# Cross-attention and two local-attention layers on eight cores: a running maximum per query tile, the subtractions on VectorE, the identity loaded first

### What is the reference?

```python
def reference(x, ctx, ...):                      # x: 1 x 1024 x 128, ctx: 1 x 6404 x 128, all float32
    h = layernorm(x)
    q = h @ Wq.T + bq;  k = ctx @ Wk.T;  v = ctx @ Wv.T + bv
    probs = softmax(q @ k.T / sqrt(128))         # one head over all 6404 keys
    x = x + (probs @ v) @ Wo.T + bo
    y = layernorm(x)
    for l in range(2):                           # windowed attention: 8 heads of 64, window 64
        hs = shift_token(y)
        q, k, v = split(hs @ wqkv[l])
        q, k = rotary(l2norm(q) * q_scale[l], l2norm(k) * k_scale[l])
        y = y + local_attention(q, k, v) @ wo[l]
        g = layernorm(shift_token(y)) * ln_g[l] + ln_b[l]
        a, b = split(g @ w1[l] + b1[l])
        y = y + (a * gelu(b)) @ w2[l] + b2[l]
    return x + y
```

### What does the change do?

The running maximum: VectorE keeps one 128x512 maximum in `top`, and takes each group of four tiles into it as it arrives, with a tensor_tensor max; the fill of the 51st tile with a lowest value goes. The ten subtractions of tile 0 that GpSimd made go to VectorE, where all subtractions now stand between the maxima in a new order. The identity is the first load of ScalarE's queue, bq the third, with its product in an instruction group of its own after the first transpose. BUSY_FIRST is the number of filler matmuls at four places before the first scores. The turn of tile 1's maximum stands after the fifth instead of the third group of weigh(0), its spread after the seventh instead of the fifth. The table of times of the local attention (STEP_AT, of which four rows are shown) has new numbers, its fillers new places, and the two groups of heads change places in it.

```diff
@@ -34,67 +34,67 @@
 STEP_AT = dict(
...
-    scores0=(19.08, 33.19, 72.03, 68.75),
-    scores1=(20.19, 34.83, 72.72, 70.39),
+    scores1=(19.08, 32.73, 68.88, 69.56),
+    scores0=(20.19, 34.37, 68.19, 71.20),
...
@@ -114,25 +114,23 @@
 WHEN.update({(step, g, 1): at for step in GROUP_AT for g, at in GROUP_AT[step].items()})
 ORDER = sorted(WHEN, key=WHEN.get)
 QUERY1_AFTER = 2
-BUSY_FIRST = [6, 4, 1, 3]
+BUSY_FIRST = [8, 2, 0, 0]
 BUSY_AT = {('turn_q', 0, 0): 2,
            ('proj_x', 0, 1): 2,
-           ('scores0', 0, 0): 3,
-           ('turn_p0', 0, 0): 4,
-           ('weigh0', 0, 0): 3,
-           ('turn_k', 0, 1): 6,
-           ('turn_o1', 0, 0): 2,
-           ('turn_p0', 0, 1): 5,
-           ('turn_p1', 0, 1): 3,
-           ('turn_o1', 0, 1): 2,
-           ('proj_o', 0, 1): 2,
-           ('turn_f', 0, 1): 4,
-           ('feed', 0, 0): 2,
-           ('proj_k', 1, 0): 3,
-           ('turn_q', 1, 1): 16,
-           ('turn_p1', 1, 1): 3,
-           ('turn_p0', 1, 0): 2,
-           ('turn_p1', 1, 0): 3,
+           ('scores1', 0, 0): 3,
+           ('weigh1', 0, 0): 3,
+           ('turn_q', 0, 1): 5,
+           ('scores1', 0, 1): 3,
+           ('turn_p1', 0, 1): 4,
+           ('turn_p0', 0, 1): 3,
+           ('shift', 0, 1): 2,
+           ('turn_f', 0, 0): 5,
+           ('turn_f', 0, 1): 2,
+           ('feed', 0, 1): 2,
+           ('turn_y', 1, 1): 1,
+           ('turn_q', 1, 0): 17,
+           ('turn_p1', 1, 0): 2,
+           ('turn_p0', 1, 0): 3,
            ('shift', 1, 1): 2,
            ('turn_f', 1, 1): 7,
            ('turn_f', 1, 0): 2,
@@ -194,7 +192,6 @@
...
     EPS = 1e-5
-    LOWEST = -3e38
@@ -224,13 +221,7 @@
...
-    MAX_OF = [(0, 4), (4, 8), (8, 12), (12, 13)]
-    MAX_AFTER = {last - 1: i for i, (first, last) in enumerate(MAX_OF)}
-
-
-    SUB0_DVE = [4, 7, 10]
-    SUB0_POOL = [g for g in range(NG) if g not in SUB0_DVE]
-    EXP0_AFTER = {6: 0, 8: 1, 9: 2, 11: 3, 12: 4}
+    EXP0_AFTER = {7: 0, 8: 1, 9: 2, 11: 3, 12: 4}
     SUB1_EARLY, EXP1_EARLY = LATE_SUB, LATE_EXP
@@ -293,7 +284,7 @@
...
         qT = sb("qT", [P, NT, P])
-        top = sb("top", [P, NT, len(MAX_OF), P])
+        top = sb("top", [P, NT, G, P])
         nm = sb("nm", [P, NT])
@@ -369,7 +360,7 @@
...
         ld_qkv, ld_g, ld_mask, ld_wo, ld_f = (sem(s) for s in ("ld_qkv", "ld_g", "ld_mask", "ld_wo", "ld_f"))
-        half_set, ones_set, low_set = sem("half_set"), sem("ones_set"), sem("low_set")
+        half_set, ones_set = sem("half_set"), sem("ones_set")
         dve_link, pool_link = sem("dve_link"), sem("pool_link")
@@ -378,7 +369,7 @@
...
             sem(s) for s in ("top_ready", "top_turned", "nm_ready", "nm_spread", "negm_ready"))
-        sub0_dve, sub0_pool, sub1_ready = sem("sub0_dve"), sem("sub0_pool"), sem("sub1_ready")
+        sub_ready = [sem(f"sub_ready{j}") for j in range(2)]
         exp_ready = [sem(f"exp_ready{j}") for j in range(2)]
@@ -496,7 +487,7 @@
...
                 pe.wait_ge(top_ready, j + 1)
-                for i in range(len(MAX_OF)):
+                for i in range(G):
                     m = pe.transpose(psum[:, 4, i * P:(i + 1) * P], top[:, j, i, :], ident)
@@ -522,15 +513,16 @@
...
             pe.wait_ge(ld_wq, 16)
-            pe.wait_ge(ld_bq, 16)
-            pe.matmul(psum[:, 4, 0:D], w4[:, 0, :], w4[:, 1, :], start=True, stop=True)
-            pe.matmul(psum[:, 4, D:D + 1], w4[:, 1, :], bqc[:, :], start=True, stop=True).then_inc(pre_pe, 1)
+            pe.matmul(psum[:, 4, 0:D], w4[:, 0, :], w4[:, 1, :], start=True, stop=True).then_inc(pre_pe, 1)
             keep_busy(BUSY_FIRST[1], psum[:, 0, :])
...
                     keep_busy(BUSY_FIRST[2], psum[:, 0, :])
+                if t == 0:
+                    pe.wait_ge(ld_bq, 16)
+                    pe.matmul(psum[:, 3, 0:1], w4[:, 1, :], bqc[:, :], start=True, stop=True).then_inc(pre_pe, 1)
                 pe.wait_ge(x_moved, t + 1)
@@ -558,17 +550,17 @@
...
                     pe.wait_ge(bvr_ready, 1)
-                    pe.wait_ge(pre_act, 2)
+                    pe.wait_ge(pre_act, 3)
                     pe.matmul(psum[:, 6, D:2 * D], w4[:, 2, :], woT, start=True, stop=True)
                     pe.matmul(psum[:, 6, 2 * D:3 * D], bvr[:, :], woT, start=True, stop=True).then_inc(pre_pe, 1)
-            pe.wait_ge(pre_act, 3)
+            pe.wait_ge(pre_act, 4)
             pe.wait_ge(bias_made, 1)
...
                 m = weigh(0, g)
-                if g == 2:
+                if g == 4:
                     turn_top(1)
-                if g == 4:
+                if g == 6:
                     pe.wait_ge(negm_ready, 1)
@@ -779,9 +771,9 @@
...
+            act.dma_start(ident, mats[:, 0, :]).then_inc(ld_m, 16)
+            act.dma_start(w4[:, 0, :], Wq).then_inc(ld_wq, 16)
             act.dma_start(bqc[:, :], bq.rearrange("(p a) -> p a", a=1)).then_inc(ld_bq, 16)
-            act.dma_start(w4[:, 0, :], Wq).then_inc(ld_wq, 16)
-            act.dma_start(ident, mats[:, 0, :]).then_inc(ld_m, 16)
@@ -791,17 +783,11 @@
...
                 if has_tail(g):
-                    act.wait_ge(low_set, 1)
                     m = act.copy(S[j][0:TAIL, KT, :], b[0:TAIL, n * P:(n + 1) * P])
...
             def expo(j, g):
-                if j == 1:
-                    act.wait_ge(sub1_ready, g + 1)
-                elif g in SUB0_DVE:
-                    act.wait_ge(sub0_dve, SUB0_DVE.index(g) + 1)
-                else:
-                    act.wait_ge(sub0_pool, SUB0_POOL.index(g) + 1)
+                act.wait_ge(sub_ready[j], g + 1)
                 n = len(tiles_of(g))
@@ -817,11 +803,15 @@
...
             act.wait_ge(pre_pe, 1)
-            act.copy(pre[:, D:2 * D + 1], psum[:, 4, 0:D + 1]).then_inc(pre_act, 1)
+            act.copy(wqk, psum[:, 4, 0:D]).then_inc(pre_act, 1)
...
                 act.copy(xT[:, t, :], psum[:, 6 - t, 0:P]).then_inc(x_moved, 1)
+                if t == 0:
+                    act.wait_ge(pre_pe, 2)
+                    act.copy(bqk, psum[:, 3, 0:1]).then_inc(pre_act, 1)
+                    act.wait_ge(pre_act, 2)
                 act.wait_ge(q_made, t + 1)
@@ -833,26 +823,22 @@
...
                 if g == 3:
-                    act.wait_ge(pre_pe, 2)
+                    act.wait_ge(pre_pe, 3)
                     act.copy(woT, psum[:, 6, 0:D]).then_inc(pre_act, 1)
...
                 if g == 8:
-                    act.wait_ge(pre_pe, 3)
+                    act.wait_ge(pre_pe, 4)
                     act.copy(wvo[:, :], psum[:, 6, D:2 * D]).then_inc(pre_act, 1)
...
             done = max(EXP0_AFTER.values()) + 1
-            for g in range(done, 9):
+            for g in range(done, 8):
                 expo(0, g)
             move_negm(1)
-            expo(0, 9)
-            expo(0, 10)
-            expo(1, 0)
-            expo(0, 11)
-            expo(1, 1)
-            expo(0, 12)
-            for g in range(2, EXP1_EARLY):
+            for g in range(8, NG):
+                expo(0, g)
+            for g in range(EXP1_EARLY):
                 expo(1, g)
@@ -975,16 +961,6 @@
...
-            pool.wait_ge(negm_ready, 1)
-            for g in SUB0_POOL:
-                n = len(tiles_of(g))
-                s = S0[:, g * G:g * G + n, :]
-                m = pool.tensor_tensor(s, s, negm[:, 0, :].unsqueeze(1).broadcast_to([P, n, P]), ALU.add)
-                if has_tail(g):
-                    s = S0[0:TAIL, KT, :]
-                    m = pool.tensor_tensor(s, s, negm[0:TAIL, 0, :], ALU.add)
-                m.then_inc(sub0_pool, 1)
-
             pool.wait_ge(ld_mask, 32)
@@ -1062,9 +1038,6 @@
...
             link(dve.memset(mid[B2_ROW:B2_ROW + 1, :, NBLK - 1, :], 1.0))
-            for j in range(NT):
-                m = dve.memset(S[j][:, KT, :], LOWEST)
-            m.then_inc(low_set, 1)
@@ -1072,19 +1045,24 @@
...
-            def highest(j, i):
-
-                first, end = MAX_OF[i]
-                dve.wait_ge(scores_moved, j * NG + end)
-                ts = slice(first * G, min(end * G, KT + 1))
-                return dve.tensor_reduce(top[:, j, i, :], S[j][:, ts, :].rearrange("p t r -> p r t"), AX_X, ALU.max)
+            def highest(j, g):
+
+                dve.wait_ge(scores_moved, j * NG + g + 1)
+                n = len(tiles_of(g))
+                b = S[j][:, 0:G, :] if g == 1 else top[:, j, 0:n, :]
+                m = dve.tensor_tensor(top[:, j, 0:n, :], b, S[j][:, g * G:g * G + n, :], ALU.max)
+                if has_tail(g):
+                    m = dve.tensor_tensor(top[0:TAIL, j, n, :], top[0:TAIL, j, n, :], S[j][0:TAIL, KT, :], ALU.max)
+                    m.then_inc(top_ready, 1)
+                else:
+                    link(m)
...
                 dve.wait_ge(top_turned, j + 1)
-                dve.tensor_reduce(nm[:, j:j + 1], psum[:, 4, 0:len(MAX_OF) * P], AX_X, ALU.max, negate=True)\
+                dve.tensor_reduce(nm[:, j:j + 1], psum[:, 4, 0:G * P], AX_X, ALU.max, negate=True)\
```

(112 more changed lines are left out.)

### What does the profiler show before the change?

How to read it: one execution, slowest core, us unless ns; L and a number is a source line. 1 busy time by engine, 2 the same in 40 slices (tenths; PEclk the granted TensorE clock), 3 DMA queues, 4 the chain that set the end, 5 groups by cost and what they waited for, 6 DMA issues and landing times.

```text
span 174.6 us, 2814 instructions; the slowest of 8 cores (164.8 to 174.6 us)
## 1 busy us (share of the span) xinstructions
PE 152.5 (87%) x1049; PEld 130.2 (75%) x1049; DVE 95.9 (55%) x194; ACT 77.1 (44%) x201; POOL 44.4 (25%) x57
## 2 busy tenths in 40 slices
PE   0398999898279999999698989999969979999984
PEld 0398999897269999878457778884656668898883
DVE  4020498699994952396469523436995621031434
ACT  3014555479503970322862492247604594302062
POOL 1110000089995000075054100203746100000100
PEclk9999988898779989999999999999995555555899
DMA  5898799246872000000000000000000000000000
GB/s 70 225 298 271 217 258 283 77 114 251 235 248 41 13 0 2 4 0 2 0 0 4 0 0 4 0 0 0 0 6 0 0 2 0 4 0 0 0 0 19
DMA packets 14869, 11.54 MB, mean 66 GB/s; under 512 B 3640, under 2 KB 13192, under 8 KB 14856
## 3 DMA queue, kind: packets, MB, share of 16 engines
q1 hardware_dynamic: 14424, 11.24, 22.8%
q10 hardware_dynamic: 432, 0.13, 0.3%
HBM read 11.29 MB, written 0.08 MB: 65 GB/s over the span
## 4 chain that ended last, share of the span: by engine, by line
PE 61%; DVE 22%; ACT 7%; DMA 3%; issue 3%; POOL 2%; ACTq 0%; DVEq 0%
PE psum L515 12%; PE psum L480 11%; DVE top L1080 9%; PE psum L490 7%; ACT prob L912 6%; PE psum L702 4%; PE psum L729 3%; PE psum L757 3%; DMA mat<-in_mats_dram 3%; DVE S L1091 3%; PE psum L614 3%; PE psum L664 3%; PE psum L708 2%; PE psum L768 2%; PE psum L654 2%
## 5 line engine op out<-in xcount | busy, mean ns | idle before, releaser
L480 PE MATMUL psum<-mat 128*128 128x128 f32 x188 | 31.1, 315 | 9.3 <-DMA mat<-in_mats_dram 7.1
L480 PEld LDWEIGHTS psum<-mat 128*128 128x128 f32 x188 | 27.1, 220 | 11.3 <-DMA mat<-in_mats_dram 7.1
L515 PEld LDWEIGHTS psum<-vals,S 128*128 128x128 f32 x200 | 25.9, 209 | 5.7 <-issue 5.5
L515 PE MATMUL psum<-vals,S 128*128 128x129 f32 x200 | 26.6, 294 | 3.8 <-issue 3.8
L1080 DVE TENSOR_REDUCE top<-S 128x128 f32<-128x2048 f32 (+1 forms) x8 | 23.2, 2930 | 10.6 <-ACT S L792 10.6
L490 PE MATMUL psum<-qT,keyT 128*128 128x128 f32 x200 | 25.8, 292 | 0.0
L490 PEld LDWEIGHTS psum<-qT,keyT 128*128 128x128 f32 x200 | 25.0, 207 | 0.3 <-issue 0.3
L792 ACT COPY S<-psum 128x512 f32<-128x512 f32 (+1 forms) x26 | 14.8, 569 | 11.4 <-PE psum L490 11.1
L982 POOL TENSOR_TENSOR S<-S,negm 128x512 f32<-128x512 f32 (+1 forms) x10 | 13.4, 1373 | 25.3 <-ACT negm L815 25.3
L912 ACT ACTIVATE prob<-psum,nb,rinv 128x192 f32<-128x192 f32 (+2 forms) x32 | 14.5, 463 | 8.1 <-DVE nb L1222 8.1
L1028 POOL TENSOR_TENSOR rinv<-ss,minus_half 128x8 f32<-128x8 f32 x8 | 13.1, 1641 | 9.5 <-DVE ss L1166 9.4
(11 more groups left out here) (138 smaller groups left out, 206.8 us busy)
## 6 DMA issues: line engine op xcount, KB each, us to landing
vals<-in_ctx_dram SPq DMA_DIRECT2D x5, 640.0 KB, 11.1
keyT<-in_ctx_keys_dram SPq DMA_DIRECT2D x4, 512.0 KB, 9.4
wqkv_sb<-in_L_ffn_wqkv_dram SPq DMA_DIRECT2D x1, 1536.0 KB, 17.9
w_sb<-in_L_ffn_w_dram SPq DMA_DIRECT2D x1, 682.0 KB
keyT<-in_ctx_keys_dram SPq DMA_DIRECT2D x1, 642.0 KB, 11.8
keyT<-in_ctx_keys_dram SPq DMA_DIRECT2D x2, 256.0 KB, 6.0
rotl<-in_rot_tab_dram SPq DMA_DIRECT2D x2, 256.0 KB, 6.1
wo_sb<-in_L_ffn_wo_dram SPq DMA_DIRECT2D x1, 512.0 KB, 17.9
```

Of the source, the lines that this page charges most:

```text
L480: pe.matmul(into[:, 0:P], ident, ident, start=True, stop=True)
L515: m = pe.matmul(o, S[j][:, t, :], vals[:, t, 0:D + 1], start=t == 0, stop=False)
```

### How long did it take before?

| | |
|---|---|
| time, median of 3 runs | 176.34 us (176.09 to 177.21) |
| the profiled execution: time, span of the slowest core | 176.42 us, 174.6 us (core 2) |
| busy: PE, DVE, ACT, POOL | 152.5, 95.9, 77.1, 44.4 us |
| chain that ended last, by engine | PE 61%, DVE 22%, ACT 7%, DMA 3%, issue 3%, POOL 2% |
| DVE reductions to `top` (L1080) | x8, 2930 ns mean |
| from issue to landing: identity (third in its queue), Wq (second), bq (first) | 5.4, 3.5, 2.8 us |
| mean granted TensorE clock: core 2; lowest and highest of the cores | 0.871; 0.865 and 0.937 |

### Did it help?

The edit saved 3.0% of the run time.

The changed kernel takes 171.52 us (median, 171.16 to 174.36) beside 176.22 us for the kernel before in the same runs: 4.7 us less, a ratio of 0.970 with a 95% interval of 0.9615 to 0.979. The forecast was 169.3 us, 166.3 to 173.0.

The account below looks back on a forecast made before the run. TensorE was taken to bound the kernel except where it stands still. The terms 3 + 2.3 + 1.3 + 1 = 7.6 us, with about 1 us perhaps given back, became 176.3 - 7 = 169.3 us, range 166.3 to 173.0.

Parts of the forecast that it names:

- The start: Before the first scores: identity loaded first lands some 3 us sooner, so scores begin about 3 us earlier, near 11 us.
- The middle: From scores(1) through weigh(0): gains of 2.3 us, 1.3 us and 1 us, with weigh(0) ending near 55 us.
- a shorter wait before weigh(0): Between scores(1) and weigh(0): TensorE's 3.80 us standstill shrinks, gaining about 2.3 us.
- the turn of the second maximum: At the turn of the second maximum: TensorE's 1.32 us wait for VectorE goes.
- the last maximum of tile 1 and the bias then follow the last copy by about 1.5 us, where TensorE stood 3.8: Before weigh(0): VectorE finishes about 1.5 us after ScalarE's last copy, against a 3.8 us TensorE standstill, gaining about 2.3 us.
- keep up with ScalarE's copies: In the middle: VectorE's thirteen subtractions and twelve maxima, about 0.6 us each, keep pace with ScalarE's copies.
- The 0.6 us: In the middle: the expected time of each VectorE subtraction and each maximum of the same shape.
- The 1 us for the clock: First weigh groups, 1.47 us each against 0.97 later, may keep the higher clock, worth another 1 us.
- GpSimd's part: VectorE subtractions take 1.74 us while GpSimd subtracts, 0.59 without; VectorE's added ten times 0.59 us fits before weigh(1).
- The rest of the kernel moves forward unchanged: The remainder of the kernel simply starts earlier, with no gain or loss of its own.
- The 1 us set aside for what is given back: About 1 us may be lost to the slowest core's varying clock, the denser stretch or the reordered local attention.
- The rival: Clock falls longer under denser work, or new local-attention order adds waits: costs 9 us, 178 us; chance 0.03 slower by over 1%.

### Why the prediction came near, and which of its steps missed

The main cause of the 4.7 us is the earlier start. The identity, loaded first, let TensorE begin at 3.5 us instead of 7.1, and the first scores moved from 13.75 to 9.7 us (medians of the cores). With the new start alone the kernel took 171.9 us beside 175.6: 3.7 us. With all of the change but the new start it took 173.6 us: 2.0 us. The rest is the running maximum and the subtractions without GpSimd, in their new order, most of whose worth stayed hidden behind a wait that the change kept.

- The start, forecast at 3 us, gave 4.05. The mechanism was right and its size somewhat low: TensorE began 3.6 us sooner (medians), since the identity took 2.2 to 3.1 us from issue to landing instead of 4.0 to 5.9 and was issued 0.9 us earlier. The other 0.5 us lie between the identity and the first scores, where the fillers and the product with bq changed too.
- The middle was forecast at 4.6 us (2.3 for a shorter wait before weigh(0), 1.3 for the turn of the second maximum, 1 for the clock) and gave 1.15. The turn's wait went, as forecast: on every core the second maximum was done before weigh(0) began, so its later place in the list was not needed for that. A wait that the prediction leaves out went too, 0.46 us (median; 1.26 on two cores) at the turn of the first maximum inside scores(1). The step that failed is "the last maximum of tile 1 and the bias then follow the last copy by about 1.5 us, where TensorE stood 3.8": they follow by 2.8 us (median; on core 5 by 3.3, copy until 37.81, bias until 41.13), where it was 2.5 before, and TensorE's wait before weigh(0) went from 3.3 to 3.6 us (medians) instead of shrinking by 2.3. The difference 3.8 - 1.5 also set two unlike spans against each other: 3.8 us counts from the end of scores(1), 1.5 from the last copy. From the last copy, the bias had followed by 3.0 us on the core the forecast was read from (core 2, the slowest before).
- It failed because VectorE does not "keep up with ScalarE's copies". When scores(1) ends, it still has a subtraction, three maxima, the tail and the bias ahead of it, 0.95 + 2.09 + 0.40 + 0.41 us. Most of that is the length of the list: at 0.6 us each for the four large ones it would still be 3.2 us, by these rows an estimate. The 0.6 us was read from thirteen independent subtractions (7.65 us) and applied to maxima that each wait for the one before, at 0.69 us each. The Trainium skill, "VectorE: DVE Perf Modes", in its section on the TRN2 errata, gives (N + 151)/0.96 ns for one float32 tensor_tensor, 691 ns at 512 elements, and the trace agrees (three in 2.09 us).
- The bias addition stood last in that list although nothing it needs is late. Its sum stood ready 5.3 us before it (35.42 against 40.72). With that one instruction moved ahead, TensorE's wait fell from 4.17 to 0.22 us, and from the end of scores(1) to the last group of weigh(0) it took 12.2 us instead of 18.1, on the same core. So the forecast gain of the middle, and more, was in the change, behind one instruction's place; for the time of the kernel this is not shown, since cores held at 0.79 or lower set it in all four executions (177.85 us). In the kernel before, the same move gave a wait of 3.97 to 6.46 us for the second maximum, and on the four cores at full clock weigh(0) ended 2.6 us later than before, counted from the first scores: there the reductions themselves were late. Both together are needed.
- The 1 us for the clock failed with it: after 4.17 us without work TensorE's granted clock was 0.82 in the stretch from 37 to 50 us, and in it 0.50, the lower level, from 42.2 to 45.2. The first 24 matmuls of weigh(0) took 4.56 us, as on the same core before, and the first 40 took 6.35; without the wait the clock stayed at 1.00 and the 40 took 4.74. The wait does not always bring the lower level: one core, in another execution of the changed kernel, stood 3.60 us and stayed at 1.00 (4.70 us for the 40). With the bias moved ahead, no core fell to it between 20 and 62 us.
- GpSimd's part was read rightly. A VectorE subtraction beside it took 1.74 us, without it 0.58 to 0.69, while a large reduction took 3.7 us with and without it. "SBUF — State Buffer" of the Trainium skill, in the section on who interferes with whom, says that VectorE instructions with two SBUF inputs contend with GpSimd's reads and reductions do not; the trace agrees on both.
- "The rest of the kernel moves forward unchanged" held: from the end of weigh(1) to the end of a core it takes 95.3 us beside 95.4 (medians), and 95.4 with the old table put back. The 1 us set aside for what is given back was hardly needed (0.25 in weigh(1)). The rival, a slower kernel by the clock or by the new order, did not come; the new order of the local attention is neutral.

The errors, 1.05 us too little at the start and 3.45 too much in the middle, partly cancelled: 4.05 + 1.15 - 0.25 = 4.95 us by the milestones, 4.7 by the time of the slowest core, 7.0 forecast. (The terms of the forecast, 7.6 less the 1 set aside, make 6.6; it took off 7.) That the time fell inside the range is in part luck. So is the end of weigh(0), forecast near 55 us and measured at 55.4 (median): it was counted down from 62.8 us on the slowest core before, core 2, where it went to 56.9, while the median had been 60.6.

What stays open: why pairs of cores are held at 0.81 in some executions and whether a denser middle makes that likelier, as the four executions with the bias moved might suggest. Open too is how the middle's gain divides between the running maximum, the work without GpSimd and the new order, which no run took apart.

### What carries over to other kernels?

Before a faster operation is priced on a path, list all that its engine must do between the last input and the signal that the waiting engine needs; an instruction whose operands are ready early belongs ahead of the slow work. Where two waits stand on one engine, removing one alone may only move it, or cost time, as the longer second wait here did. List the waits of all stages, not only the largest: one of 0.5 to 1.3 us inside scores(1) went unnoticed. Price dependent instructions by the duration of one, not by the pace of independent ones. Small loads that gate a long chain go first in their queue: here the earlier identity, 3.6 us by the starts of TensorE, was worth more than the rewritten maxima.

### What did the runs show of the hardware?

- The clock of 0.81 came by pairs of neighbouring cores, not by dies: in the profiled execution with the bias moved, cores 2 and 3 and cores 6 and 7 had 0.81 from 20 to 60 us, cores 0, 1, 4 and 5 had 1.00. "TensorE: Matmul & The Clock Gate" of the Trainium skill, Part 1, has a limiter that takes a whole die to 13/16 once three of its cores run dense matmuls; the level agrees with the 0.81 of the rows, the whole die does not.
- The last layer's clock spreads the cores by more than the change is worth. In the profiled execution of the kernel before, core 3 took 89.6 us after weigh(1) and core 0 97.8 us. The clock of core 3 was back at 0.99 from 145 to 160 us, that of core 0 was 0.50 there.
- A load of 64 KB landed 2.2 to 3.1 us after issue as the first of its queue, and 4.0 to 5.9 us as the third, behind one of 0.5 KB and one of 64 KB (eight cores each).
